# Start of a fused attention and feed-forward kernel: bias rows of the second buffer moved back, one store moved forward, first slot's projections in two halves

### What is the reference?

```python
q, k, v = split_heads(x @ Wq + bq), split_heads(x @ Wk + bk), split_heads(x @ Wv + bv)
scores = einsum('bhqd,bhkd->bhqk', q, k) * scale + slopes[:, None, None] * (pos_k - pos_q)
ctx = einsum('bhqk,bhkd->bhqd', softmax(scores), v)
x = layernorm(x + ctx @ Wo + bo)
y = (gelu(x @ W1[7] + b1[7]) @ W2[7] + b2[7]) * softmax(x @ Wr.T)[:, 7:8]
out = layernorm(x + y)
```

### What does the change do?

The bias rows get one semaphore for each buffer. Those of buffer 0 are issued where all were issued; those of buffer 1 behind the loads of both halves of batch 0, and the first maximum of batch 1 waits for them. The copy of the constant rows to DRAM is issued first of all DMAs. The third store of batch 0 (q, second half) goes ahead of the first loads, and the second loads stand ahead of slot -1, right behind the fourth store. In slot -1 each projection is taken as two halves of three products, the first four steps earlier than the second, and VectorE's read of it stands one step later, behind the next step's maximum. Later slots keep their order.

```diff
+def late(kind, s):
+    return kind == "proj" and s == FIRST
...
         def _(sync):
+            sync.dma_start(rows_dram, io["rows"]).then_inc(rows_in, 16)
             sync.dma_start(w_raw[0], weights[0]).then_inc(weight_in[0], 16)
...
-            sync.dma_start(rows_dram, io["rows"]).then_inc(rows_in, 16)
...
-            sync.wait_ge(rows_in, 16)
-            for i in range(2):
+            def bias_rows(i):
                 for odd in range(2):
                     row = HALF * odd + ROW_BIAS
-                    sync.dma_start(qs[i][row:row + 2].bitcast(F32), rows_dram[2:4, odd]).then_inc(rows_set, 16)
-                    sync.dma_start(ks[i][row:row + 4].bitcast(F32), rows_dram[:, odd]).then_inc(rows_set, 16)
+                    sync.dma_start(qs[i][row:row + 2].bitcast(F32), rows_dram[2:4, odd]).then_inc(rows_set[i], 16)
+                    sync.dma_start(ks[i][row:row + 4].bitcast(F32), rows_dram[:, odd]).then_inc(rows_set[i], 16)
...
-                if within(s, -1, BATCH - 2):
+                if within(s, 0, BATCH - 2):
                     wait(sync, exp_full, s * STEPS)
                     load(s + 1, 1 - e, 1)
...
+            sync.wait_ge(rows_in, 16)
+            bias_rows(0)
             sync.wait_ge(xt_low, 2)
             sync.dma_start(xt[:], xt_view[1]).then_inc(x_in, 16)
             save(0, 0, 0)
             save(0, 0, 1)
+            save(0, 1, 0)
             load(0, 0, 0)
-            save(0, 1, 0)
             save(0, 1, 1)
+            load(0, 0, 1)
+            bias_rows(1)
             slots(sync, slot)
...
+                if a == 1 and n == 0:
+                    pe.wait_ge(rows_set[1], 16 * 4)
...
+            def project(i, c, s):
+                if c == 0:
+                    wait(pe, side_read, used(s, "proj", i) - 1)
+                    pe.wait_ge(xt_low, s * 2 + 6)
+                k, f = i % 2, i // 2
+                at = slice(f * P, (f + 1) * P)
+                nc.tensor.matmul(ps_side[:], w_hi[:, k, c, at], xt_hi[:, c], start=c == 0, stop=False)
+                nc.tensor.matmul(ps_side[:], w_hi[:, k, c, at], xt_lo[:, c], start=False, stop=False)
+                return nc.tensor.matmul(ps_side[:], w_lo[:, k, c, at], xt_hi[:, c], start=False, stop=c == CH - 1)
             def fill(kind, i, s):
-                wait(pe, side_read, used(s, kind, i) - 1)
                 if kind == "proj":
-                    pe.wait_ge(xt_low, s * 2 + 6)
-                    k, f = i % 2, i // 2
-                    last = three_products(ps_side[:], [
-                        (w_hi[:, k, c, f * P:(f + 1) * P], w_lo[:, k, c, f * P:(f + 1) * P], xt_hi[:, c], xt_lo[:, c])
-                        for c in range(CH)])
+                    if s > FIRST:
+                        project(i, 0, s)
+                    last = project(i, 1, s)
+                else:
+                    wait(pe, side_read, used(s, kind, i) - 1)
...
                     for kind, i in uses_at(s, u):
                         fill(kind, i, s)
+                    for kind, i in uses_at(s, u + 4):
+                        if s == FIRST and kind == "proj":
+                            project(i, 0, s)
...
-            pe.wait_ge(rows_set, 16 * 8)
+            pe.wait_ge(rows_set[0], 16 * 4)
...
-                    for kind, i in uses_at(s, u - 1) if u else uses_at(s - 1, STEPS - 1):
-                        if kind in LATE:
-                            read(kind, i, s if u else s - 1, e if u else 1 - e)
+                    for kind, i in uses_at(s, u - 1):
+                        if late(kind, s):
+                            read(kind, i, s, e)
                     for kind, i in uses_at(s, u):
-                        if kind not in LATE and kind != "v":
+                        if kind != "v" and not late(kind, s):
                             read(kind, i, s, e)
```

More of the change, by code:

```diff
@@ L45 @@
         (35, "proj", 0), (39, "ct", 3), (43, "proj", 1), (47, "cb", 0), (51, "proj", 2), (55, "nm", 0), (59, "proj", 3), (63, "cb", 1))
-LATE = ()
 HIGH_AT = {15: 0, 23: 1}
@@ L162, in attention @@
         rows_in = sem("rows_in")
-        rows_set = sem("rows_set")
+        rows_set = [sem(f"rows_set{i}") for i in range(2)]
         weight_hi = sem("weight_hi")
```

### What did one profiled run look like?

How to read it: one execution, slowest core, us unless ns; L and a number is a source line. 1 busy time by engine, 2 the same in 40 slices (tenths; PEclk the granted TensorE clock), 3 DMA queues, 4 the chain that set the end, 5 groups by cost and what they waited for, 6 DMA issues and landing times. The chain is left out here.

```text
span 1439.2 us, 23473 instructions
## 1 busy us (share of the span) xinstructions
PE 1352.1 (94%) x8455; PEld 821.3 (57%) x8455; DVE 1070.6 (74%) x1681; ACT 835.0 (58%) x1492; POOL 168.9 (12%) x153
## 2 busy tenths in 40 slices
PE   3789999999999999999999999985699999999997
PEld 2344444444444444444444444333599999999997
DVE  3777888888888889888888888814456656565665
ACT  2067777777777777777777777761333333333331
POOL 0000001001001000000010010011222222222221
PEclk8599999999999999999999999977799999999999
DMA  7565474564572653854645726001511212112120
GB/s 151 133 119 116 106 133 98 125 134 106 131 147 87 151 124 99 149 109 114 136 107 138 138 77 117 17 16 46 165 45 44 87 44 81 50 46 86 44 87 30
DMA packets 101860, 141.54 MB, mean 98 GB/s; under 512 B 11352, under 2 KB 55912, under 8 KB 101736
## 3 DMA queue, kind: packets, MB, share of 16 engines
q1 hardware_dynamic: 101776, 140.44, 41.1%
HBM read 89.01 MB, written 50.46 MB: 97 GB/s over the span
## 5 line engine op out<-in xcount | busy, mean ns | idle before, releaser
L478 ACT ACTIVATE probs<-ps_exp 128x512 f32<-128x512 f32 x1024 | 562.4, 596 | 189.9 <-PE ps_exp L357 187.5
L584 DVE TENSOR_REDUCE mx<-ps_max 128x2 f32<-128x1024 f32 x512 | 614.8, 1216 | 67.0 <-PE ps_max L382 66.3
L357 PE MATMUL ps_exp<-qs,ks 52*128 52x512 f32 x1024 | 408.2, 468 | 12.5 <-ACT probs L478 12.5
L382 PE MATMUL ps_max<-ks,qs 50*128 50x512 f32 x1024 | 371.7, 458 | 28.2 <-DMA ks<-k_parts_dram 18.6
L357 PEld LDWEIGHTS ps_exp<-qs,ks 52*128 52x128 f32 x1024 | 166.1, 186 | 314.9 <-ACT probs L478 273.8
L367 PE MATMUL ps_pv<-probs,vals 128*32 128x512 f32 x2048 | 278.1, 616 | 0.1
L955 ACT ACTIVATE act_out<-ps,b 128x512 f32<-128x512 f32 x128 | 88.2, 689 | 182.7 <-PE ps L897 182.5
L382 PEld LDWEIGHTS ps_max<-ks,qs 50*128 50x128 f32 x1024 | 147.8, 189 | 38.4 <-issue 21.6
L915 PE MATMUL ps<-w_hi,h_hi 128*128 128x256 f32 x512 | 148.1, 289 | 1.2 <-issue 1.1
L1035 DVE CAST h_hi<-act_out 128x512 fp32r<-128x512 f32 x128 | 57.5, 450 | 118.1 <-ACT act_out L955 117.8
L915 PE MATMUL ps<-w_lo,h_hi 128*128 128x256 f32 x512 | 144.3, 282 | 0.0
(11 more groups left out here) (117 smaller groups left out, 1709.8 us busy)
## 6 DMA issues: line engine op xcount, KB each, us to landing
qs<-q_parts_dram SPq DMA_DIRECT2D x192, 128.0 KB, 5.3
ks<-k_parts_dram SPq DMA_DIRECT2D x192, 128.0 KB, 6.1
q_parts_dram<-q_parts SPq DMA_DIRECT2D x64, 256.0 KB, 2.0
k_parts_dram<-k_parts SPq DMA_DIRECT2D x64, 256.0 KB, 6.8
rows_to_turn<-attn_out SPq DMA_DIRECT2D x18, 512.0 KB, 4.6
xt<-in_inputs_turned SPq DMA_DIRECT2D x16, 512.0 KB, 3.8
x_res<-in_L_attn_inputs SPq DMA_DIRECT2D x16, 512.0 KB, 4.2
attn_out<-normed SPq DMA_DIRECT2D x16, 512.0 KB, 6.0
```

The source lines that it names most:

```text
L357: nc.tensor.matmul(ps_exp[u % 2][:], ks[e][low:low + ROWS_EXP, c, kt * P:(kt + 1) * P], qs[e][low:low + ROWS_EXP, c, :], start=True, stop= ...
L382: last = nc.tensor.matmul(ps_max[n % 2][:, odd, :], qs[e][low:low + ROWS_MAX, c, qt * P:(qt + 1) * P], ks[e][low:low + ROWS_MAX, c, :], st ...
L478: nc.scalar.activation(probs[:, u % 8, :], ps_exp[u % 2][:], ACT.Exp).then_inc(exp_done, 1)
L584: nc.vector.tensor_reduce(mx[:, c // 4, qt, :].rearrange("p (o c) -> p o c", o=2)[:, :, c % 4:c % 4 + 1], ps_max[n % 2][:], AX_X, ALU.max) ...
```

### How long did it take before?

| | before |
|---|---|
| time, median of 3 (lowest to highest) | 1445.33 us (1445.20 to 1445.66) |
| profiled execution, its time / its span | 1441.03 us / 1439.2 us |
| PE / DVE / ACT busy, share of the span | 94% / 74% / 58% |
| first 36 us (one slice of the page): PE / DVE busy, tenths | 3 / 3 |
| granted TensorE clock at 0-20, 30-40, 40-50, 50-60, 60-70, 70-80, 80-90 us | 1.00, 0.50, 0.51, 0.66, 0.50, 0.67, 0.97 |
| PE busy in 20-30, 30-40, 40-50, 60-70 us | 0.00, 1.28, 7.72, 8.78 us |

### What did the forecast say?

The prediction took only the start to change, a chain of stores, first loads and slot -1's maxima up to slot 0. Its gains, 2.6 + 2.0 = 4.6 us, gave 1440.7 us, range 1436.5 to 1443.8.

### Faster or slower?

The kernel now needs 0.74% less time.

| | before | after |
|---|---|---|
| time, first comparison (median of 8 each) | 1445.49 us (1438.08 to 1448.83) | 1431.51 us (1430.12 to 1439.13) |
| ratio, 95% interval | | 0.9926 [0.9902, 0.9950] |
| second comparison (17 and 6 executions) | 1445.32 us (1437.56 to 1450.84) | 1436.09 us (1433.31 to 1438.03) |
| ratio, 95% interval | | 0.9934 [0.9907, 0.9960] |
| profiled execution, time / span | 1441.03 / 1439.2 us | 1431.49 / 1429.7 us |

What follows compares the result with a forecast made beforehand.

Steps and rivals of the forecast that it cites:

- what the start gives should reach the end whole: After slot 0: later slots run unaltered, so the 4.6 us gained at the start should last to the kernel's end.
- A clock that rises earlier: TensorE's clock: rising earlier, it would add to the 4.6 us; no size was given.
- the bias rows were in front of the stores: Start: 24 bias rows of 16 KB, held by few DMA engines, with the stores queued behind; halving them frees 3.8 us.
- The term of the first loads: Start: 3.8 us freed, about 1.2 us given back, so the first maximum starts some 2.6 us earlier.
- 1.2 us were to be given back: Start: the third store ahead of the loads and the rows' copy before the first weights cost about 1.2 us, an estimate.
- The term of slot -1: Slot -1: 0.9 us saved twice, 1.5 us on the first projection, about 1.3 us lost at the last; net 2.0 us.
- The forecast cycle: Slot -1: with half projections a cycle takes about 6.6 us instead of about 7.5 us, saving 0.9 us twice.
- The first projection: Slot -1: its half starts under earlier maxima, which saves 1.5 us.
- from the end of the third projection to slot 0: End of slot -1: the last projection's first half blocks TensorE until the transposed maxima are read; about 1.3 us lost.
- The sum: Whole kernel: 2.6 us from the first loads plus 2.0 us in slot -1 gives 4.6 us.
- The range: Whole kernel: 1436.5 to 1443.8 us around the predicted 1440.7 us.

### Why was the prediction wrong?

The prediction was that the change gains 2.6 us because the first loads of batch 0 land earlier, and 2.0 us in slot -1, the stretch of row maxima with half projections between them; that these 4.6 us reach the end whole, since nothing later is altered; and so 1440.7 us, with 1436.5 as the lower bound. Measured were 1431.5 us against 1445.5, and 1436.1 us against 1445.3 in a second series. The direction was right, the size was not. The gain has two parts. The larger one is the change's: 5.2 and 5.3 us in the two series at equal clock, that is, with the time that TensorE spends at half clock taken out, at the 0.287 us per microsecond which 110 executions give. The main cause of it is that the second buffer's bias rows no longer stand in front of the stores. The other part, 4.6 and 3.9 us between the means, goes with less time at half clock (100 against 116 us, 112 against 126 us), and in the profiles that time differs mostly late in the kernel, where the prediction put nothing. The 4.6 us are against 29 further executions of the kernel before, with a mean of 1442.4 us; the clocks of the eight in the first comparison, with a mean of 1444.9 us, are not on record.

- **The step that failed is "what the start gives should reach the end whole": it put at nothing what the clock does behind the start.** A clock that rises earlier was named as a possible addition, without a size. Between the two profiled executions the lead was 5.04 us at the first exponential of the last attention slot, 15, and 9.49 us at the first feed-forward product. That stretch, the drain, took 101.7 us in place of 106.1 us, because TensorE's clock came back sooner there (0.76 and 0.82 in two stretches of 20 us, against 0.61 and 0.63). It is not a fixed gain of the change: another execution of the changed kernel had a drain of 105.7 us, the changed kernel with doubled projections in slot 7 had 106.2 us, and with the second buffer's rows put back in front, slot 15 no sooner than before, it was 101.8 us. Over eight profiles the drain's length went with its time at half clock, from 38 us there (100.6 us long) to 78 us (111.5 us long). The section "What's actually happening" of the Trainium skill's "TensorE: Matmul & The Clock Gate" says that what watches TensorE's activity runs freely and does not start anew with a kernel; the traces agree so far as one kernel's drain was 101.7 us in one execution and 105.7 us in another, but no run here shows that this is the reason.
- **The main cause of the gain was foreseen: the bias rows were in front of the stores.** With only the second buffer's rows put back in front, the first loads were issued at 25.71 us, not 19.97 us (24.96 us in the kernel before), and the gain at equal clock fell from 5.2 us to 1.3 us. The Trainium skill, "DMA: Bandwidth & Descriptors", section "Why a DMA increments its semaphore by 16 and not by 1", says that a DMA issued by a sequencer such as SyncE's uses the largest number of engines up to 16 that divides the slowest dimension of both sides, and the lowest-numbered ones. For the rows' two and four partitions that would mean two and four engines; the trace agrees in that, once the other engines had run dry, what was left behind the rows moved at 51 GB/s on 13% of the 16 engines, some two of them.
- **The term of the first loads was mis-sized: 2.6 us forecast, 5.3 us measured** (first maximum 38.66 to 33.37 us). It rested on 3.8 us for half the rows, 192 KB at the 51 GB/s of the quiet stretch before the first loads. That stretch was misread as the rows: the last row packet ended at 21.9 us, and what moved at 51 GB/s until 24.9 us were smaller packets queued behind. The rows had moved earlier, beside other traffic; with half of them gone the last row packet ahead of the loads ended 5.1 us earlier (16.8 us) and the loads were issued 5.0 us earlier. Of this 1.2 us were to be given back, for the third store and the rows' copy at the front. With these two and the rows back in front the first loads came 0.75 us later than before, and 0.3 us later than in a second profile of the old order, so 1.2 us did not show.
- **The term of slot -1 was mis-sized the other way: 2.0 us forecast, 0.55 us in the profiled executions** (35.28 to 34.73 us from the first maximum to the first exponential of slot 0). The forecast cycle, one projection with its maxima, was 6.6 us in place of 7.5, and two cycles did take 13.16 us in place of 14.96, the 1.8 us forecast; but this was luck, since TensorE was at full clock in part of them (0.84 from 50 to 55 us). In another execution of the same kernel, at half clock throughout, a cycle took 7.08 us, so that two save 0.8 us, and the whole stretch took 35.73 us, 0.45 us more than before (where TensorE was at 0.83 from 50 to 55 us too, but each cycle took 7.48 us all the same). VectorE still waits 1.34 and 0.37 us in each cycle there, where before it waited 2.20 us. The first projection gave 0.8 us in place of 1.5, and from the end of the third projection to slot 0 2.06 us were lost in place of 1.3: the last projection's first half stands behind the read of the transposed maxima. At equal clock the halves were worth 0.9 ± 0.3 us without the new order of DMAs and 1.6 ± 0.4 us with it; one profile of each does not show where.
- **The sum came out by luck: 4.6 us forecast, 5.2 and 5.3 us (± 0.4) at equal clock.** One term was too small by 2.7 us, the other too large by some 1.5 us in the profiled executions. There the lead was 5.83 us at slot 0 and 5.04 us at slot 15.
- **The range was too narrow from the base up.** Three executions within 0.5 us looked like a firm 1445.33 us. In 46 further ones the same kernel took 1435.7 to 1450.8 us, and the profiled one of the outset already 1441.0 us.

What stays open: whether the changed kernel has less half-clock time as a rule. It had in both series (100 and 112 us, against 116 and 126 us before), but with work added in slot 7, and in slots 7 and 8, it had 121 and 122 us. That the drain's clock goes with where the work falls was expected and is not borne out, so no rule for it is shown.

### What carries over to other kernels?

Constants written into few partitions by large packets can hold up what is queued behind them: here 12 rows of 16 KB held the first loads back by 5.7 us (25.71 us with them in front, 19.97 us without). Issue what is needed late behind the first transfers that something waits for. Before a rate read from a strip is used as the price of a transfer, see which packets move at it. When two kernels' times spread by more than the difference sought, compare them at equal granted clock, and compare the traces marker by marker, not by the ends alone. A late stretch in which TensorE is not full can double a gain made at the start, or take it back: here the drain alone took anything from 100.6 to 111.5 us.

### What did the runs show of the hardware?

Over 110 executions one microsecond at half clock cost 0.287 us of time, not a half. A likely reason, not tested, is that part of that time is spent waiting: TensorE was busy 2.4 us of the last 16.1 us of the drain before, at a clock of 0.50. The drain of the same instructions took 100.6 to 111.5 us in eight profiles, with 38 to 78 us of it at half clock. From the issue of the first loads to the first maximum on VectorE it took 13.4 to 14.9 us over the eight profiles, and 13.7 and 14.9 us in the two that have the order of DMAs of before, so a single profile places such a stretch to a microsecond or two only.
